# Experts in two phases with an eight-bank turn for the second layers, and the last two token tiles completed singly

## The diff under test

All second layers move behind the last first layer. They run in the order of `ORDER`: for the first pair of token tiles all eight experts, then for the second pair, whose last two experts are taken tile by tile. Each output has a bank of its own, the eight banks by turns, and each is announced and freed singly. The transposed routing weights and the bias product move one expert later, and VectorE's order follows. The sum of the first pair is normed and stored during the second phase; tiles 2 and 3 are normed and stored singly.

```diff
@@ -27,7 +27,7 @@
 LIMIT = 7.0
 SILU_LIMIT = float(ALPHA * LIMIT / (1.0 + np.exp(-ALPHA * LIMIT)))
 EULER = float(np.e)
-LAG = 3
+AHEAD = 8
 
 
 FIRST = {"ident": P, "wab": 2 * NS, "bab": 2, "cols": 3, "log_gamma": 1}
@@ -231,7 +231,6 @@
         wtsT_done = sem("wtsT_done")
         bias_done = sem("bias_done")
         hid_done = sem("hid_done")
-        last_done = sem("last_done")
         acc_done = sem("acc_done")
         g_ready = sem("g_ready")
         l_ready = sem("l_ready")
@@ -250,12 +249,12 @@
         Z1T, MISC = 6, 7
         SPLIT = (4, 5)
         EARLY = 4
+        AFTER_WEIGHTS, AFTER_BIAS = 3, 4
         AFTER_X = 4
         BEFORE_SKIP = (4, 6)
         BEFORE_H = 3
         SLOTS = (2, 4, 0)
-        Y2 = (6, 7)
-        LAST = (4, 5, 0, 1)
+        Y2 = (6, 4, 5, 7, 0, 1, 2, 3)
 
         PAIRS = 2
         PT = TT // PAIRS
@@ -266,13 +265,13 @@
         def l_slot(e):
             return SLOTS[(2 * e + 1) % 3]
 
-        def y2_tile(e, j):
-
-            if e == NE - 2:
-                return bank[:, l_slot(NE - 1) + j // PT, (j % PT) * D:(j % PT + 1) * D]
-            return bank[:, Y2[e % 2], j * D:(j + 1) * D]
-
-
+        ORDER = [(e, j) for i in range(PAIRS) for e in range(NE) for j in range(i * PT, (i + 1) * PT)]
+        ORDER[-2 * PT:] = [(e, j) for j in range(PT, TT) for e in range(NE - 2, NE)]
+
+        def y2_tile(n):
+            return bank[:, Y2[n % AHEAD], 0:D]
+
+        ENDS = [slice(0, PT)] + [slice(j, j + 1) for j in range(PT, TT)]
 
 
         WARM = (10, 4, 4, 3, 13)
@@ -309,10 +308,10 @@
 
             sp.dma_start(b2_s[:], b2).then_inc(b2_in, 16)
 
-            for i in range(PAIRS):
-                sp.wait_ge(fin_done, PT * (i + 1))
-                sp.dma_start(out[pair_cols(i), :].rearrange(by_tile, p=P), fin[:, tiles(i), :]).then_inc(out_done, 16)
-            sp.wait_ge(out_done, 16 * PAIRS)
+            for t in ENDS:
+                sp.wait_ge(fin_done, t.stop)
+                sp.dma_start(out[t.start * P:t.stop * P, :].rearrange(by_tile, p=P), fin[:, t, :]).then_inc(out_done, 16)
+            sp.wait_ge(out_done, 16 * len(ENDS))
 
         @block.gpsimd
         def _(pool):
@@ -359,8 +358,10 @@
             rstd_first(2)
 
 
-            for i in range(PAIRS):
-                rstd(3, i)
+            for n, t in enumerate(ENDS):
+                pool.wait_ge(var_done[3], n + 1)
+                pool.tensor_tensor(rs[:, 3, 1, t], var[:, 3, 1, t], half[:, 0:t.stop - t.start],
+                                   ALU.pow).then_inc(rs_done[3], 1)
 
         @block.scalar
         def _(act):
@@ -461,14 +462,14 @@
             for e in range(NE):
                 silu(e)
                 linear(e)
-                if e == LAG - 1:
+                if e == AFTER_WEIGHTS:
                     act.wait_ge(wtsT_ready, 1)
                     act.activation(wtsT[:], bank[0:NE, MISC, :], ACT.Identity, scale=ALPHA).then_inc(wtsT_done, 1)
 
 
-            for i in range(PAIRS):
-                act.wait_ge(plain_done[3], i + 1)
-                for j in pair(i):
+            for n, t in enumerate(ENDS):
+                act.wait_ge(plain_done[3], n + 1)
+                for j in range(t.start, t.stop):
                     act.activation(On[:, j, :], acc[:, j, :], ACT.Identity,
                                    bias=nmean[:, 2, j:j + 1]).then_inc(centred, 1)
 
@@ -762,18 +763,13 @@
                     dve.scalar_tensor_tensor(acc[:, j, :], X1u[:, j, :], rs[:, 2, 0, j:j + 1],
                                              bank[:, MISC, j * D:(j + 1) * D], ALU.mult, ALU.add).then_inc(acc_done, 1)
 
-            def add_tile(e, j, output):
-                dve.wait_ge(acc_done, TT * e + j + 1)
-                dve.scalar_tensor_tensor(acc[:, j, :], output, wts[:, j, e:e + 1], acc[:, j, :], ALU.mult,
-                                         ALU.add).then_inc(acc_done, 1)
-
-            def add_expert(e):
-                dve.wait_ge(y2_done, e + 1)
-                for j in range(TT):
-                    if e == NE - 2 and j == PT:
-
-                        dve.wait_ge(y2_done, e + 2)
-                    add_tile(e, j, y2_tile(e, j))
+            def add(n):
+                e, j = ORDER[n]
+                dve.wait_ge(y2_done, n + 1)
+                dve.wait_ge(acc_done, j + 1 if e == 0 else TT + ORDER.index((e - 1, j)) + 1)
+                ins = dve.scalar_tensor_tensor(acc[:, j, :], y2_tile(n), wts[:, j, e:e + 1], acc[:, j, :], ALU.mult,
+                                               ALU.add)
+                ins.then_inc(acc_done, 1)
 
             def w1_rest(e):
                 dve.wait_ge(w1_round, e + 1)
@@ -788,50 +784,55 @@
             w1_rest(EARLY + 2)
             gate_hidden(1, clip(1))
             w1_rest(EARLY + 3)
+            gate_hidden(2, clip(2))
             residual()
-            gate_hidden(2, clip(2))
-            begin_sum()
-            gate_hidden(LAG, clip(LAG))
-            for e in range(LAG + 1, NE - 1):
-                clipped = clip(e)
-                add_expert(e - LAG - 1)
-                gate_hidden(e, clipped)
-            add_expert(NE - LAG - 2)
+            for e in range(3, NE - 1):
+                gate_hidden(e, clip(e))
+                if e == AFTER_BIAS + 1:
+                    begin_sum()
             halves = [slice(h, h + 1) for h in range(HB)]
             clipped = [clip(NE - 1, h) for h in halves]
             for h in range(HB):
                 gate_hidden(NE - 1, clipped[h], halves[h])
-            for e in range(NE - LAG - 1, NE - 1):
-                add_expert(e)
 
 
             def sum_tile(j):
-                dve.wait_ge(acc_done, TT * NE + j + 1)
+                dve.wait_ge(acc_done, TT + ORDER.index((NE - 1, j)) + 1)
                 return acc[:, j, :]
 
-            def add_last(j):
-                dve.wait_ge(last_done, j + 1)
-                add_tile(NE - 1, j, tile_of(LAST, j))
-
-            def negate_sum_mean(i):
-                dve.tensor_scalar(nmean[:, 2, tiles(i)], mv[:, 3, tiles(i), 0], -1.0, None,
-                                  ALU.mult).then_inc(plain_done[3], 1)
-
-            for j in range(PT):
-                add_last(j)
-            stats(3, 0, sum_tile, meanwhile=lambda: add_last(PT))
-            negate_sum_mean(0)
-            for j in range(PT + 1, TT):
-                add_last(j)
-            stats(3, 1, sum_tile)
-            negate_sum_mean(1)
-            dve.wait_ge(x1_done, TT)
-            for i in range(PAIRS):
-                dve.wait_ge(rs_done[3], i + 1)
-                for j in pair(i):
+            def sum_stats(t, meanwhile=None):
+                read = [loose(dve.bn_stats(st[:, 3, j, :], sum_tile(j))) for j in range(t.start, t.stop)]
+                if meanwhile:
+                    meanwhile()
+                for j, upto in zip(range(t.start, t.stop), read):
+                    settle(upto)
+                    loose(dve.bn_aggr(mv[:, 3, j, :], st[:, 3, j, :]))
+                settle()
+                dve.tensor_scalar(var[:, 3, 1, t], mv[:, 3, t, 1], 1.0, EPS, ALU.mult, ALU.add).then_inc(var_done[3], 1)
+                dve.tensor_scalar(nmean[:, 2, t], mv[:, 3, t, 0], -1.0, None, ALU.mult).then_inc(plain_done[3], 1)
+
+            def finish(k):
+                t = ENDS[k]
+                dve.wait_ge(rs_done[3], k + 1)
+                for j in range(t.start, t.stop):
                     dve.wait_ge(centred, j + 1)
                     dve.scalar_tensor_tensor(fin[:, j, :], On[:, j, :], rs[:, 3, 1, j:j + 1], X1[:, j, :],
                                              ALU.mult, ALU.add).then_inc(fin_done, 1)
+
+            first_half = PT * NE
+            for n in range(first_half + PT):
+                add(n)
+            sum_stats(ENDS[0])
+            dve.wait_ge(x1_done, TT)
+            for n in range(first_half + PT, 2 * first_half - PT):
+                add(n)
+                if n == first_half + 4 * PT:
+                    finish(0)
+            sum_stats(ENDS[1], meanwhile=lambda: add(2 * first_half - PT))
+            add(2 * first_half - 1)
+            sum_stats(ENDS[2])
+            finish(1)
+            finish(2)
 
         @block.tensor
         def _(pe):
@@ -979,18 +980,23 @@
                 return pe.matmul(to, hid[:, e, h, j * P:(j + 1) * P], w2_s[:, e, h * D:(h + 1) * D],
                                  start=(h == 0), stop=(h == HB - 1))
 
-            def mlp2(e):
-                pe.wait_ge(hid_done, e + 1)
-
-                if e == NE - 2:
+            def second(n):
+                e, j = ORDER[n]
+                if n < PT * NE and j == 0:
+                    pe.wait_ge(hid_done, e + 1 if e < NE - 1 else NE - 1 + HB)
+                if n >= AHEAD:
+                    pe.wait_ge(acc_done, TT + n - AHEAD + 1)
+                elif Y2[n] == MISC:
+                    pe.wait_ge(acc_done, TT)
+                elif Y2[n] - l_slot(NE - 2) in range(HB):
+                    pe.wait_ge(l_done, HB * (NE - 1))
```

(33 more changed lines are left out.)

## The computation

```python
def block(x):                       # per core: x is 512 x 128
    x = x + layernorm(attn(layernorm(x)))         # attn: state mixing by FFT and a scan
    x = x + layernorm(ffn(layernorm(x)))
    return x

def ffn(x):
    t = x * rsqrt(mean(x*x) + EPS) * norm_scale
    w = softmax over the 2 best of 8 gate logits, 0 for the others
    for e in range(8):                            # all experts, weighted
        h = t @ w1[e] + b1[e]                     # 128 -> 512
        g, l = min(h[even], 7), clip(h[odd], -7, 7)
        acc += w[:, e] * ((g * sigmoid(1.702 * g) * (l + 1)) @ w2[e] + b2[e])   # 256 -> 128
    return x + acc
```

## Baseline

| | |
|---|---|
| median of 3 runs | 79.41 us (79.32 to 79.89) |
| the profiled execution | 79.94 us, span 78.1 us on core 4 |
| busy, share of the span | PE 88%, VectorE (DVE) 74%, ScalarE (ACT) 54%, GpSimd (POOL) 15% |
| chain that ended last | PE 62%, DVE 19%, DMA 5%, ACT 4% |

### Profiler output for the unedited kernel

The page is one execution under the profiler, slowest core; times in us unless marked ns, Lnnn a source line. Parts: engine busy times, 40 slices in busy tenths (PEclk is TensorE's granted clock), DMA queues, the critical chain, the costliest instruction groups (busy, mean ns, idle before and its releaser), DMA issues.

```text
span 78.1 us, 1208 instructions; the slowest of 8 cores (76.6 to 78.1 us)
## 1 busy us (share of the span) xinstructions
PE 68.4 (88%) x394; PEld 48.7 (62%) x394; DVE 57.9 (74%) x227; ACT 42.5 (54%) x74; POOL 11.4 (15%) x24
## 2 busy tenths in 40 slices
PE   3996899998994899899999999999999999999200
PEld 1322484663521624498877879888898988999100
DVE  2428478999989699390999999809467398998960
ACT  6104689917499103579699990491927649000330
POOL 3036900000000075300560000000000000000340
PEclk9999999999999758999999999999999999999998
DMA  0869989970000000000000000000000000000013
GB/s 5 155 125 274 338 254 329 260 296 17 8 0 0 0 0 0 0 0 4 0 0 0 0 8 0 0 0 4 0 0 0 0 0 0 8 0 0 0 38 96
DMA packets 2262, 4.34 MB, mean 56 GB/s; under 512 B 200, under 2 KB 1488, under 8 KB 2128
## 3 DMA queue, kind: packets, MB, share of 16 engines
q1 hardware_dynamic: 2256, 4.26, 19.5%
HBM read 4.00 MB, written 0.26 MB: 55 GB/s over the span
## 4 chain that ended last, share of the span: by engine, by line
PE 62%; DVE 19%; DMA 5%; ACT 4%; issue 3%; POOL 2%; POOLq 1%; SPq 1%; DVEq 0%
PE bank L979 19%; PE bank L955 10%; PE bank L960 10%; PE bank L956 10%; DMA X<-in_x 5%; PE bank L847 4%; PE bank L904 3%; POOL rs L330 2%; ACT L403 2%; PE bank L1024 1%; DVE q L607 1%; PE bank L914 1%; PE bank L867 1%; DVE q L609 1%; POOLq L55 1%
## 5 line engine op out<-in xcount | busy, mean ns | idle before, releaser
L457 ACT ACTIVATE glu<-bank,b1g 128x512 f32<-128x512 f32 x16 | 10.9, 689 | 9.5 <-PE bank L960 9.4
L847 PE MATMUL bank<-idle 128*128 128x512 bf16 x48 | 14.3, 451 | 1.6 <-DVE idle L522 1.2
L979 PEld LDWEIGHTS bank<-w_s,hid 128*128 128x128 f32 x128 | 15.0, 192 | 0.5
L979 PE MATMUL bank<-w_s,hid 128*128 128x128 f32 x128 | 15.2, 276 | 0.0
L330 POOL TENSOR_TENSOR rs<-var,half 128x2 f32<-128x2 f32 x8 | 5.9, 737 | 56.9 <-DVE var L503 56.8
L955 PE MATMUL bank<-tT_hi,w_hi 128*128 128x512 f32 (+1 forms) x34 | 13.5, 398 | 0.4 <-ACT tT_hi L440 0.4
L956 PE MATMUL bank<-tT_hi,w_lo 128*128 128x512 f32 (+1 forms) x34 | 12.9, 381 | 0.0
L960 PE MATMUL bank<-tT_lo,w_hi 128*128 128x512 f32 (+1 forms) x34 | 12.6, 381 | 0.0
L847 PEld LDWEIGHTS bank<-idle 128*128 128x128 bf16 x48 | 4.9, 113 | 10.5 <-issue 4.0
L451 ACT ACTIVATE lin<-bank,b1l 128x512 f32<-128x512 f32 x16 | 10.9, 689 | 0.1
L754 DVE SCALAR_TENSOR_TENSOR hid<-glu,lin 128x1024 f32<-128x1024 f32 (+1 forms) x9 | 9.8, 1104 | 0.4
(11 more groups left out here) (134 smaller groups left out, 85.1 us busy)
## 6 DMA issues: line engine op xcount, KB each, us to landing
w_s<-in_w SPq DMA_DIRECT2D x4, 512.0 KB, 8.6
w_s<-in_w SPq DMA_DIRECT2D x1, 1024.0 KB, 13.0
third_s<-in_third SPq DMA_DIRECT2D x1, 348.0 KB, 5.8
X<-in_x SPq DMA_DIRECT2D x2, 128.0 KB, 3.3
out<-fin SPq DMA_DIRECT2D x2, 128.0 KB, 1.9
second_s<-in_second SPq DMA_DIRECT2D x1, 128.0 KB, 4.8
first_s<-in_first SPq DMA_DIRECT2D x1, 99.0 KB, 3.9
b_s<-in_b SPq DMA_DIRECT2D x1, 4.0 KB
```

Of the source, the lines that this page charges most:

```text
L457: act.activation(glu[:, e, h, :], bank[:, g_slot(e) + h, :], ACT.Silu, bias=b1g[:, e, h:h + 1], scale=ALPHA).then_inc(g_done, 1)
L847: pe.matmul(bank[:, to, :], idle[:, 0:P], idle[:], start=True, stop=True)
L979: return pe.matmul(to, hid[:, e, h, j * P:(j + 1) * P], w2_s[:, e, h * D:(h + 1) * D], start=(h == 0), stop=(h == HB - 1))
```

## A guess before measuring

TensorE was taken to bound the changed part, ending near 72.8 us without gaps; tail savings of about 0.35, 0.27 and perhaps 0.1 us, less a little, take 0.7 us off 79.41 us: 78.7 us, between 78.0 and 79.8 us.

## Measured

Faster: a run takes 1.2% less time than it did.

| | before | after |
|---|---|---|
| median, first timing | 79.36 us (79.22 to 79.89, 4 runs) | 78.31 us (78.11 to 78.81, 4 runs), ratio 0.9875 (0.9838 to 0.9912) |
| median, timed again | 79.41 us (11 runs) | 78.81 us (6 runs), ratio 0.9929 (0.9894 to 0.9965) |
| profiled execution | 79.94 us, span 78.1 us | 78.21 us, span 76.4 us |

What follows compares the result with a forecast made beforehand.

Steps and rivals of the forecast that it cites:

- TensorE stays the bound and gets no gap: Second layers: reordered, none removed; 32 tile outputs take 14.3 us from about 58.5 us, TensorE still ending near 72.8 us.
- 0.03 us an expert to spare: Back-to-back first layers: ScalarE evicts an expert in 2.76 us against TensorE's 2.8 us, just enough, with three slots as slack.
- Eight banks bridge VectorE's late start; it catches up after about 15 outputs: Start of second layers: sums some 2.4 us late, banks hold 3.6 us of outputs, catching up 0.17 us an output.
- The forecast's 0.28 us a sum: VectorE's sums of second-layer outputs: 0.28 us each, against TensorE's 0.447 us an output.
- VectorE's 2.4 us: After the last first layer: VectorE still gates expert 7, so its sums start some 2.4 us late.
- The gain lies in the tail, from taking the last tile singly: Tail: one tile instead of two cuts statistics with aggregation about 0.35 us, final pass 0.27 us, store perhaps 0.1 us.
- The power, forecast to stay: Tail, between statistics and final pass: the power's 0.80 us stays with one tile.
- a small loss: Tail: the dependent additions of the last tile give a little of the gain back.
- the store: End of the tail: a single tile's store saves perhaps 0.1 us.
- The missing term: First pair's sum, norm and store: predicted to end under TensorE's work, with no gain counted for it.
- The risk: VectorE has about 0.3 us to spare before the last tiles: First pair's 1.7 us of VectorE work could stall TensorE, ending at 80.3 us; slower by over 1% given 0.14.

## Looking back

### Why the prediction was right on the time and wrong on where the gain comes from

The main cause: the kernel ends sooner because the first pair is closed (statistics and final pass, about 1.7 us of VectorE, and its store) while TensorE still works, and no longer holds up the last pair's sums around TensorE's end; once that is so, the single completion adds its part. With the phases alone, the last two tiles still taken as a pair, the stretch from the first expert matmul to the end fell from 44.87 to 44.37 us; with the single completion alone, in the old order, it rose to 45.09 us; with both it is 43.95 us. The forecast was 78.7 us; the measured medians are 78.31 us and, timed again, 78.81 us. The rows of VectorE in the kernel before show what stood in the way; TensorE ends at 72.8 us:

```profile
72.21 0.48 DVE L495 BATCH_NORM_STATS2 st<-acc 128x6 f32<-128x128 f32 x2
...
73.07 0.16 DVE L503 TENSOR_SCALAR var<-mv 128x2 f32<-128x2 f32 x1
...
73.20 0.34 DVE L767 SCALAR_TENSOR_TENSOR acc<-bank,wts,acc 128x128 f32<-128x128 f32 x1
```

- *TensorE stays the bound and gets no gap.* Right. From the first expert matmul to the last it takes 39.2 us in both kernels, the second layers come at 0.447 us an output, and ScalarE, which by the forecast had 0.03 us an expert to spare in the back-to-back first layers, never held it up. The clock did not differ: the windows of both traces show a granted clock of 1.00 there, the upper of its two levels, 2.4 GHz.
- *Eight banks bridge VectorE's late start; it catches up after about 15 outputs.* Right, and it came sooner: the first ten sums came every 0.26 us and then VectorE waited for TensorE. The forecast's 0.28 us a sum is a row of four sums, 1.12 us, over four; as the row holds the whole 0.35 us of the last one, their starts are 0.26 us apart. It also counted VectorE's 2.4 us from the start of the phase, when no output is ready yet. That the banks were needed is shown by the run with four: TensorE stopped after four outputs, the expert stage took 1.3 us more, and the kernel 79.46 us, more than the 79.17 us of the kernel before in the same job.
- *The gain lies in the tail, from taking the last tile singly: 0.35 us of statistics, 0.27 us of final pass, 0.1 us of store.* This is the step that failed. The place was right, the terms were not. Completing tiles 2 and 3 singly, on top of the phases, is worth 0.1 us up to the last pass: the passes do shrink, but tile 2's statistics now come ahead of the last sum, which starts 0.3 us after TensorE's end and not at once, and one tile costs more than half of two (statistics 0.29 us against 0.48, aggregation 0.18 against 0.30, variance 0.15 against 0.17). The Trainium skill, page "VectorE: DVE Perf Modes", section "The TRN2 errata — SBUF-src ops pay a fixed extra latency per instruction", says that VectorE's operations on SBUF operands are slower than specified by a fixed cost for each instruction, not by a factor; these rows agree in that half the data takes well over half the time.
- *The same step against the kernel before, term by term.* The final pass lost its 0.27 us. From the start of the last sum to the power, the time went from 1.24 to 1.15 us, 0.1 us where the forecast had 0.35. The power, forecast to stay, went from 0.80 to 0.65 us. The last sum starts 0.1 us sooner after TensorE's last matmul, where the forecast had a small loss. With the store's 0.3 us this makes 0.92 us; the forecast added up 0.72 us. That 78.7 us came out well is in part luck: one term was too large, and three were missing or too small.
- *The same step, the store.* It was mis-sized at 0.1 us: 64 KB in place of 128 KB saved 0.3 us from the last pass to the end (2.31 against 2.62 us, and 2.62 again with the two stores joined). The Trainium skill, page "DMA: Bandwidth & Descriptors", section "Anatomy of one DMA — SWDGE (gpsimd) path", gives a fixed 2.0 us and bytes over 436 GB/s; by it half the bytes would be an estimated 0.15 us. That fit is for another path of issue; here the measured 1.9 and 1.6 us from issue to landing decide.
- *The missing term.* The prediction saw that the first pair would end under TensorE's work but gave it no price. In the kernel before, the first pair's statistics ran on VectorE from 72.2 to 73.3 us around TensorE's end at 72.8, and the last sum started at 73.2 us, 0.4 us behind it; with the phases and a pair at the end the last sum started at once. Taking this away is 0.5 us of the 0.92, measured up to the last pass: 0.39 us for the earlier sum and 0.1 us for the last pair's power, which took 0.80 us while the first pair's final passes ran on VectorE and 0.70 us without them.
- *The risk: VectorE has about 0.3 us to spare before the last tiles.* Not met, but real. With the split in pairs begun only at expert 4, so that the first pair's closing work fell on the last 8 outputs in place of the last 16, the last sum came about 1.0 us after TensorE's end in place of 0.3, and the stretch grew from 43.95 to 44.66 us. TensorE did not stall even there (39.18 us for the expert stage); VectorE alone was late. The times (ratio 0.9952 against 0.9929) do not show the difference clear of noise.

So the terms by the runs are 0.5 us for the order, 0.1 us for the single completion up to the last pass and 0.3 us for the smaller store, 0.9 us in all; the prediction had 0, about 0.6 and 0.1. Two things stay open. One is whether the order of experts had to change as a whole: the old order with the last outputs taken tile by tile was not run. The other is how much of the 0.92 us the device time shows: the two timings give 1.05 and 0.60 us, and the start of the expert stage differs by up to 2 us between the cores of one execution, which no run here explains.

### What to carry to other kernels

When the last engine to work ends behind the bound one, list everything that it does between the bound engine's last instruction and the end, and ask which of it belongs to data that were complete earlier; reordering the bound engine's work so that part of the data completes early moves that work under cover, and here it cost the bound engine nothing (39.2 us in both kernels). Splitting the last item finer paid only afterwards here, since a piece costs more than its share of the whole (statistics of one tile 0.29 us, of two 0.48) and can stand in the way of the last one. A turn of buffers must cover the time until its reader has freed the first one: here 2.8 us over 0.447 us an output, an estimate of seven banks; of the runs, four were too few and eight enough.

### What the runs showed of the hardware that was not expected

- A store of 64 KB landed 1.6 us after its issue and one of 128 KB 1.8 to 2.0 us after; three stores that became ready within 1 us took 0.41 to 0.47 us each to issue, and the end came 0.5 us later behind the last pass (2.86 us against 2.31).
- Sums read from eight PSUM banks by turns kept the pitch of sums from one bank, 0.26 us, with a wait on two semaphores each.
- The power that closes a tile or a pair took GpSimd 0.55 us for one column and 0.70 us for two, and 0.65 and 0.80 us in every case in which a final pass of VectorE ran beside it, on all eight cores of every kernel tried. No run here shows why.
